# Mamba fill: how W_out is loaded, where x_dbl is summed, and who subtracts in delta

## The chip, the cores and the metric

The kernel runs on one core of a Trainium2 chip. The metric is the device time of one execution in microseconds (us), as the median of several runs. The core has TensorE (PE, with its weight loads PEld), VectorE (DVE), ScalarE (ACT), GpSimd (POOL) and SyncE (SP). DMAs are issued by an engine and carried out by 16 DMA engines beside it. Each engine works through its own instructions in order, and the engines wait for one another on semaphores.

## The reference, cut to what matters

One layer with three residual parts: cross attention, a Mamba block, and a mixture of experts. Only the Mamba block is touched. Its core, with 16 sequences of 64 rows (1024 tokens), model width 512, inner width 1024, state 16 and rank 64:

```python
xz = x @ W_in
x_e, z = jnp.split(xz, 2, axis=-1)
xc = silu(conv(x_e, conv_w) + conv_b)        # causal, 4 taps, per channel
x_dbl = xc @ W_x
delta_r, Bmat, Cmat = x_dbl[..., :64], x_dbl[..., 64:80], x_dbl[..., 80:]
delta = jax.nn.softplus(delta_r @ W_dt + b_dt)
deltaA = jnp.exp(delta[..., None] * A[None, None])
deltaB_x = delta[..., None] * Bmat[:, :, None, :] * xc[..., None]
H = associative_scan(combine, (deltaA, deltaB_x), axis=1)
y = jnp.einsum('bldn,bln->bld', H, Cmat) + xc * D
out = (y * silu(z)) @ W_out
```

## The kernel before, in words

The 1024 tokens are cut into NQ = 4 quarters of QT = 256 columns, the 1024 inner channels into JD = 8 units of 128 partitions. For each quarter there is a fill, which makes xc, the gate, B, C and delta of the quarter, and a run of 8 x 16 = 128 steps, each with one scan on DVE. `quarters(slot, step)` writes the order out by hand: it goes through 128 slots T for each quarter q, calling `slot(q, T)` (the fill of quarter q) and `step(q - 1, j, n)` (a step of the quarter before). So the fills of quarters 1 to 3 lie between the steps of the quarter before. The fill of quarter 0 has no steps to lie between, and all engines do nothing else while it runs. Every engine walks through the same slots, so the slot numbers fix the order of an engine's instructions, and semaphores do the rest.

The fill of a quarter, unit by unit (UNIT = 8 slots apart):

- SP loads the two 128-column blocks of W_in that unit u needs (`load_win`, L869, 2 x 256 KB) into one of two buffers. The load of unit u+2 waits for the end of unit u's z product (`z_mm`).
- PE makes the x product (4 row blocks, 8 instructions, slots 0 to 3 of the unit) into `bank_x` and the z product (slots 4 to 7) into `bank_z`, both at L955 in `project`.
- ACT copies x into a padded row (`pad_x`, L1045) and makes four scaled taps (`conv`, L1056 and L1061). POOL adds them (`add_tap`, L920), ACT takes a tanh (`tanh_x`), and DVE makes xc (`gate_x`, L1151, slot GATE_X = 19). `gate_z` (L1156) makes the gate from the z product.
- At slots XDBL = 76 to 79, behind all eight units, PE sums x_dbl = W_x * xc over the units in `bank_x` (`x_dbl`, L967, 16 instructions). ACT copies it out at XCP = 84 (L1114). SP stores B and C to memory and loads them back, broadcast to all partitions, as four quarters `bc_in[0..3]` of 1 MB (L904).
- From D0 = 86, every DUNIT = 4 slots, the softplus as max(v, 0) + log(1 + exp(-|v|)): PE makes v of a unit in one of two banks, `bank_d` or `bank_z[0]` (L987). ACT takes |v| (L1081) and exp(-|v|) (L1087). DVE makes max(v, 0) (`positive`, L1164) and takes from it the rounding rest of 1 + exp(-|v|): (1 + e) - 1 in `log_rest` part 0 (L1172), minus e in part 1 (L1175), the subtract from delta in part 2 (L1182). The buffer of the rest, `spc`, is one. At LOG = 122 ACT takes the logarithm of all eight units in one instruction (L1117), and at SUM = 125 and 126 DVE adds it to delta in two halves (L1203).
- Then the steps: `prepare` makes delta * xc (L1213), `drive` times B (L1222), ACT makes exp(delta * A) (L1130), DVE scans (L1257), POOL multiplies with C (L935), PE sums over n (L1023).

At the start of the block POOL issues three loads: W_x (384 KB, L909), W_dt (256 KB, L910) and W_out (2 MB, L911). DVE halves W_out at slot D0 of quarter 0, in two instructions (L1189).

Of the kernel before, what the change touches and what calls it, by code (L numbers as in the profile page):

```python
# [59 lines left out]
def build(nc, a, out, debug=None):  # L60
# [35 lines left out]
    with whole:  # L96
# [660 lines left out]
        with ExitStack() as st:  # L757
# [38 lines left out]
            p_in, wx_in, wdt_in, wo_in = sem("params_in"), sem("wx_in"), sem("wdt_in"), sem("wout_in")  # L796
# [88 lines left out]
            with nc.Block() as block:  # L885
# [22 lines left out]
                def _(pl):  # L908
                    pl.dma_start(Wx[:, :, :], a["L0_attn_W_x"].rearrange("(j p) n -> p j n", p=P)).then_inc(wx_in, 16)  # L909
                    pl.dma_start(Wdt[:, :, :], a["L0_attn_W_dt"].rearrange("r (j p) -> r j p", p=P)).then_inc(wdt_in, 16)  # L910
                    pl.dma_start(Wout[:, :, :], a["L0_attn_W_out"].rearrange("(j p) n -> p j n", p=P)).then_inc(wo_in, 16)  # L911
# [10 lines left out]

                    def slot(q, T):
                        for k in range(TAPS):
                            for u in units(T, ADD[k], UNIT):
                                add_tap(q, u, k)

                    def step(q, j, n):
                        i = (q * JD + j) * N + n
                        if j == 0 and n == 0:  # L930
                            for c4 in range(N // 4):
                                pl.wait_ge(bc_in[c4], 16 * q + 16)
# [8 lines left out]
                def _(pe):  # L941
# [18 lines left out]
                    def x_dbl(q, js):  # L960

                        if js[0] == 0:
                            pe.wait_ge(xs, 2 + JD * (q + 1))
                            pe.wait_ge(x_cp, 1 + JD * (q + 1))
                            pe.wait_ge(wx_in, 16)
# [6 lines left out]
                    def slot(q, T):  # L972
# [4 lines left out]
                        if 0 <= T - XDBL < JD // 2:  # L977
# [23 lines left out]
                    def out_part(q, t, js):  # L1001

                        if js[0] == 0:
                            pe.wait_ge(yo, 2 + JD * (q + 1))
                            pe.wait_ge(wo_ok, 1)
# [29 lines left out]
                def _(act):  # L1035
# [68 lines left out]
                    def slot(q, T):  # L1104
# [6 lines left out]
                        if T == XCP:  # L1111
                            act.wait_ge(bc_mm, q + 1)
                            for r in (slice(0, R), slice(R, R + 2 * N)):
                                act.activation(xdbl[r, q % 2, :], bank_x[r, 0:QT], ACT.Copy).then_inc(bc_cp, 1)  # L1114
                        if T == LOG:
# [20 lines left out]
                def _(dve):  # L1136
# [30 lines left out]
                    def log_rest(q, u, part):  # L1167
                        U, uu, dl = JD * q + u, uq(q)[:, u, :], delta[:, q % 2, u, :]
                        if q == 0 and part == 0:
                            dve.wait_ge(u_ok, U + 1)  # L1170
                            dve.wait_ge(part_ok, U + 1)
                            last["rest"] = c.count(dve.tensor_scalar(spc[:, :], uu, 1.0, -1.0, ALU.add, ALU.add))  # L1172
                        elif q == 0 and part == 1:
                            dve.wait_ge(chain, last["rest"])
                            last["rest"] = c.count(dve.tensor_tensor(spc[:, :], spc[:, :], uu, ALU.subtract))  # L1175
# [8 lines left out]
                    def slot(q, T):  # L1184
                        if q == 0 and T == D0:
                            dve.wait_ge(wo_in, 16)
                            for h in range(2):
                                w = Wout[:, JD // 2 * h:JD // 2 * (h + 1), :]
                                c.count(dve.tensor_scalar(w, w, 0.5, None, ALU.mult))  # L1189
                            dve.wait_ge(chain, c.base + c.k)  # L1190
                            dve.sem_inc(wo_ok, 1)
# [3 lines left out]
                        for what, first, every, parts in ((gate_z, GATE_Z, UNIT, 1), (gate_x, GATE_X, UNIT, 1), (log_rest, D0 + 6, DUNIT, 3 if q == 0 else 2)):  # L1195
# [3 lines left out]
                        if T in (SUM, SUM + 1):  # L1199
                            dve.wait_ge(ln_ok, q + 1)  # L1200
# [4 lines left out]
                    def prepare(q, j):  # L1205
# [3 lines left out]
                        if j == 0:  # L1209
                            dve.wait_ge(dl_ok, 2 * q + 2)  # L1210
                            for c4 in range(N // 4):
                                dve.wait_ge(bc_in[c4], 16 * q + 16)
# [3 lines left out]
                    def drive(q, j, n):  # L1216
                        i = (JD * q + j) * N + n
                        if n == 0:
                            dve.wait_ge(chain, last["dx"])
                        if i >= NX:  # L1220
# [720 lines left out]
```

## Time and profile before

| | us |
|---|---|
| median of 3 runs | 1834.29 (1831.9 to 1838.06) |
| the profiled execution, its own time | 1838.3 |
| its span, first to last instruction | 1836.5 |
| Mamba block, fill of quarter 0 (from the first product at 732.24 to the first scan at 801.21) | 69.0 |
| Mamba block, steps (801 to 1360) | 559 |

All times below are microseconds from the start of the span. "x(u)" and "z(u)" are the two products of unit u of quarter 0. In a timeline row, the time in square brackets is how long the engine sat idle before the row, and what ended that. Instructions of one engine overlap a little, so the distance between two starts is what one of them costs in a row of many.

### The profile page before, as it was taken

The numbers are of one execution on the slowest core, as the hardware profiler recorded it, in microseconds if no ns is written. First come the engines' busy times: TensorE is split into PE (matmuls) and PEld (weight loads), VectorE is DVE, ScalarE is ACT, GpSimd is POOL, SyncE is SP. The second block draws the span as 40 slices with busy tenths as digits, with TensorE's granted clock in tenths as the row PEclk, the third lists the DMA queues.
The fourth block names the chain that finished last, engine by engine and source line by source line (L and its number), as shares of the span: only waits on it lengthen the run. The fifth ranks groups of instructions, "written<-read, shape, count | busy, mean of one in ns | idle before, by whom it ended". The sixth has DMA issues, their size and how long they took to land. (4 is left out here: it accounts for less than half of the span.)

```text
span 1836.5 us, 27615 instructions
## 1 busy us (share of the span) xinstructions
PE 1666.9 (91%) x7746; PEld 1269.7 (69%) x7746; DVE 1373.5 (75%) x2450; ACT 1091.6 (59%) x1995; POOL 597.0 (33%) x775
## 2 busy tenths in 40 slices
PE   6899999999999997779789879878885999999998
PEld 4488888888888885546457447534454788888886
DVE  4255546555554655189999999999986999999996
ACT  2644444444444443467667666665543888888886
POOL 0100000000000001348779778767743122222231
PEclk9899999999999998879989989989997999999999
DMA  6011111121114001432202202200038266454110
GB/s 212 24 47 47 47 46 46 49 89 46 46 46 144 0 1 29 148 116 60 103 17 65 104 12 59 92 1 1 1 93 294 83 233 217 156 167 165 24 29 1
DMA packets 90466, 144.95 MB, mean 79 GB/s; under 512 B 9616, under 2 KB 42528, under 8 KB 90384
## 3 DMA queue, kind: packets, MB, share of 16 engines
q1 hardware_dynamic: 84736, 132.47, 21.4%
q0 software_dynamic: 5648, 11.55, 2.8%
q8 instruction: 32, 0.52, 0.1%
q14 instruction: 50, 0.41, 0.1%
HBM read 216.83 MB, written 29.66 MB: 134 GB/s over the span
## 5 line engine op out<-in xcount | busy, mean ns | idle before, releaser
L935 POOL TENSOR_TENSOR state_C<-state,BC_rows 128x256 f32<-128x256 f32 x512 | 388.9, 760 | 146.9 <-DVE state L1257 133.2
L1023 PE MATMUL bankY<-state_C,ident 128*128 128x256 f32 x1024 | 340.6, 424 | 76.7 <-POOL state_C L935 74.7
L1257 DVE TENSOR_TENSOR_SCAN state<-dA,bank_dx 128x256 f32<-128x256 f32 x512 | 346.5, 677 | 16.2 <-issue 7.8
L1023 PEld LDWEIGHTS bankY<-state_C,ident 128*128 128x128 f32 x1024 | 177.5, 197 | 213.6 <-POOL state_C L935 192.7
L1130 ACT ACTIVATE dA<-delta,channel_params 128x252 f32<-128x252 f32 x512 | 247.4, 499 | 95.7 <-DVE state L1257 94.0
L668 DVE TENSOR_REDUCE neg_max<-bankS 128x1 f32<-128x512 f32 x128 | 88.3, 691 | 213.5 <-PE bankS L531 208.1
L1222 DVE TENSOR_TENSOR bank_dx<-bank_dx,BC_rows 128x256 f32<-128x256 f32 x512 | 211.4, 413 | 1.1
L865 POOL DMA_DIRECT2D channel_params<-in_L_attn_A_log x1 | 0.9, 930 | 627.0 <-POOLq L496 627.0
L267 PE MATMUL bankJ<-Wv_HL,ctxT_HL 128*128 128x512 f32 x768 | 195.1, 404 | 1.5 <-DVE ctxT_HL L280 1.5
L267 PE MATMUL bankJ<-ctxT_HL,Wk_HL 128*128 128x512 f32 x768 | 192.2, 399 | 0.0
L267 PEld LDWEIGHTS bankJ<-Wv_HL,ctxT_HL 128*128 128x128 f32 x768 | 144.4, 193 | 32.4 <-issue 1.9
L292 ACT ACTIVATE K_stacked<-bankJ,bk 64x512 fp32r<-64x512 f32 x128 | 87.4, 683 | 132.3 <-PE bankJ L267 130.7
L267 PEld LDWEIGHTS bankJ<-ctxT_HL,Wk_HL 128*128 128x128 f32 x768 | 139.6, 188 | 27.4
L617 ACT ACTIVATE prob<-bankS,neg_max 128x512 f32<-128x512 f32 x128 | 88.1, 688 | 95.0 <-DVE neg_max L668 93.8
L1749 PE MATMUL bankB<-weight_pieces_HL,slot_rowsT_HL 128*128 128x512 f32 x552 | 136.2, 404 | 4.4 <-DVE weight_pieces_HL L1868 3.0
L1771 PE MATMUL bankOut<-weight_pieces_HL,hiddenT_HL 128*128 128x512 f32 x552 | 136.7, 403 | 2.3 <-ACT xnT_then_slot_buffers L1815 2.3
L549 PE MATMUL bankO<-V,probT 128*128 128x64 f32 x1024 | 129.9, 270 | 0.0
L1749 PE MATMUL bankA<-weight_pieces_HL,slot_rowsT_HL 128*128 128x512 f32 x552 | 128.9, 389 | 0.0
L549 PEld LDWEIGHTS bankO<-V,probT 128*128 128x128 f32 x1024 | 127.1, 194 | 1.3
L1749 PEld LDWEIGHTS bankB<-weight_pieces_HL,slot_rowsT_HL 128*128 128x128 f32 x552 | 105.1, 194 | 26.7 <-DVE weight_pieces_HL L1868 3.2
L1771 PEld LDWEIGHTS bankOut<-weight_pieces_HL,hiddenT_HL 128*128 128x128 f32 x552 | 101.5, 190 | 28.5 <-DVE weight_pieces_HL L1868 5.7
L1868 DVE TENSOR_TENSOR weight_pieces_HL<-Woe,weight_pieces_HL 128x1024 fp32r<-128x1024 f32 x92 | 108.3, 1219 | 15.7 <-ACT weight_pieces_HL L1804 15.7
(254 smaller groups left out, 2829.2 us busy)
## 6 DMA issues: line engine op xcount, KB each, us to landing
Ve<-in_L_ffn_V SPq DMA_DIRECT2D x24, 2048.0 KB
We<-in_L_ffn_W SPq DMA_DIRECT2D x24, 2048.0 KB
Woe<-in_L_ffn_W_out SPq DMA_DIRECT2D x24, 2048.0 KB
slot_rows_scratch<-zeros SPq DMA_DIRECT2D x65, 258.0 KB, 7.3
ctx_rows<-in_ctx SPq DMA_DIRECT2D x16, 1024.0 KB, 6.7
Win<-in_L_attn_W_in SPq DMA_DIRECT2D x64, 256.0 KB, 3.1
BC_rows<-bc_scratch SPq DMA_DIRECT2D x16, 1024.0 KB, 10.5
xnT_then_slot_buffers<-slot_rows_scratch SPq DMA_DIRECT2D x23, 258.0 KB, 2.6
```

The lines of the kernel that those rows point to most:

```text
L267: mm = pe.matmul(bankJ[u % 2][:, :], lhs, rhs, start=(k == l == r == 0), stop=(k == KD - 1 and l == 1))
L549: mm = pe.matmul(bankO[:, u, :], probT[:, u % 2, k, :], V[:, b, k, 64 * u:64 * u + 64], start=(k == 0), stop=(k == KC - 1))
L617: act.activation(prob[:, u % 2, :], bankS[u % 2][:, :], ACT.Exp, bias=nmax[:, b, u:u + 1], accum_out=rsum[:, b, u:u + 1]).then_inc(s_exp, 1)
L668: dve.tensor_reduce(nmax[:, b, u:u + 1], bankS[u % 2][:, :], AX.X, ALU.max, negate=True).then_inc(s_max, 1)
L935: pl.tensor_tensor(hc[:, n % 4, :], hs[:, n % 4, :], BC[:, q % 2, 1, n, :], ALU.mult).then_inc(hc_ok, 1)
L1023: pe.matmul(bankY[j % 2][:, 0:QT], ident[:, :], hc[:, n % 4, :], start=False, stop=(n == N - 1)).then_inc(y_mm, 1)
L1130: act.activation(batches(dA[:, i % NA, :])[:, :, 1:S], batches(delta[:, q % 2, j, :])[:, :, 1:S], ACT.Exp, scale=chan[:, j, n:n + 1]).then ...
L1222: last["bx"][n] = c.count(dve.tensor_tensor(bx[i % NX], dx, BC[:, q % 2, 0, n, :], ALU.mult))
L1257: dve.tensor_tensor_scan(hs[:, n % 4, :], dA[:, i % NA, :], bx[i % NX], 0.0, ALU.mult, ALU.add).then_inc(sc, 1)
L1749: mm = pe.matmul(bank[h][:, :], xT[:, b, l, k, :], ring[:, k, r, 512 * h:512 * h + 512], start=(k == l == r == 0), stop=(k == KD - 1 and l ...
L1771: mm = pe.matmul(bankO[:, :], yT[:, l, j, :], ring[:, c, r, 512 * h:512 * h + 512], start=(j == l == r == 0), stop=(j == JF - 1 and l == 1))
L1868: dve.tensor_tensor(ring[:, k, 1, :], whole_piece(m, buf[m == O_], k), ring[:, k, 0, :], ALU.subtract).then_inc(lo, 1)
```

## The change

In quarter 0 alone (and in the waits that follow from it):

- W_out is loaded in four parts of 512 KB with a semaphore each. POOL issues part u (u = 0 to 3) behind the third tap of unit u, and the load of W_dt behind the third tap of unit 4. Only the load of W_x stays at the start. DVE halves each part on its own, two units later, at slots GATE_X + 1 + 2 * UNIT + 8u.
- x_dbl is summed unit by unit: the two instructions of unit u stand on PE at slot GATE_X + 8u, which is between x(u+2) and z(u+2). Since `bank_x` takes the x products meanwhile, the sum is held in `bank_d`, the bank of dt.
- The last of DVE's three instructions for the rest, the subtract from delta, goes to POOL (`subtract_rest`), behind a new semaphore `rest_ok`. The rest has two buffers (`spc` and `xD` in turn); DVE's part 0 of unit u waits until POOL has subtracted unit u-2.
- The logarithm is taken in two halves of four units, each waiting for its own four subtracts. DVE's two sums wait for one half each.
- POOL and DVE wait for a quarter of B and C (`bc_in[n // 4]`) at the step that first needs it, and no longer for all four at the first step.

```diff
@@ gpsimd
                     pl.dma_start(Wx[:, :, :], ...).then_inc(wx_in, 16)
-                    pl.dma_start(Wdt[:, :, :], ...).then_inc(wdt_in, 16)
-                    pl.dma_start(Wout[:, :, :], ...).then_inc(wo_in, 16)
+                    def subtract_rest(u):
+                        pl.wait_ge(rest_ok, u + 1)
+                        pl.tensor_tensor(delta[:, 0, u, :], delta[:, 0, u, :], (spc, xD)[u % 2][:, :],
+                                         ALU.subtract).then_inc(part_ok, 1)
                     def slot(q, T):
                         for k in range(TAPS):
                             for u in units(T, ADD[k], UNIT):
                                 add_tap(q, u, k)
+                                if q == 0 and k == TAPS - 1 and u < JD // 2:
+                                    h = slice(2 * u, 2 * u + 2)
+                                    pl.dma_start(Wout[:, h, :], ...[:, h, :]).then_inc(wo_in[u], 16)
+                                if q == 0 and k == TAPS - 1 and u == JD // 2:
+                                    pl.dma_start(Wdt[:, :, :], ...).then_inc(wdt_in, 16)
+                        if q == 0:
+                            for u in units(T, D0 + 8, DUNIT):
+                                subtract_rest(u)
@@ tensor, x_dbl
-                        if js[0] == 0:
+                        if q == 0:
+                            pe.wait_ge(xs, 2 + js[-1] + 1)
+                            pe.wait_ge(wx_in, 16)
+                        elif js[0] == 0:
...
-                            mm = pe.matmul(cols(bank_x, R + 2 * N), Wx[:, j, :], xc[:, q % 2, j, :],
+                            mm = pe.matmul(cols(bank_x if q else bank_d, R + 2 * N), Wx[:, j, :], xc[:, q % 2, j, :],
@@ tensor, slot
-                        if 0 <= T - XDBL < JD // 2:
+                        if q == 0:
+                            for u in units(T, GATE_X, UNIT):
+                                x_dbl(0, (u,))
+                        elif 0 <= T - XDBL < JD // 2:
@@ scalar, slot
-                        if T == LOG:
+                        if T == LOG and q == 0:
+                            for h in range(2):
+                                v = uq(0)[:, JD // 2 * h:JD // 2 * (h + 1), :]
+                                act.wait_ge(part_ok, 1 + JD // 2 * (h + 1))
+                                act.activation(v, v, ACT.Ln, bias=1.0).then_inc(ln_ok, 1)
+                        elif T == LOG:
@@ vector, log_rest
                         if q == 0 and part == 0:
                             dve.wait_ge(u_ok, U + 1)
-                            dve.wait_ge(part_ok, U + 1)
+                            if u > 1:
+                                dve.wait_ge(part_ok, U)
...
-                            last["rest"] = c.count(dve.tensor_tensor(spc[:, :], spc[:, :], uu, ALU.subtract))
+                            dve.tensor_tensor(rest, rest, uu, ALU.subtract).then_inc(rest_ok, 1)
@@ vector, slot
-                        if q == 0 and T == D0:
-                            dve.wait_ge(wo_in, 16)
...
+                        if q == 0:
+                            for u in units(T, GATE_X + 1 + 2 * UNIT, UNIT):
+                                if u < JD // 2:
+                                    dve.wait_ge(wo_in[u], 16)
+                                    w = Wout[:, 2 * u:2 * u + 2, :]
+                                    dve.tensor_scalar(w, w, 0.5, None, ALU.mult).then_inc(wo_ok, 1)
...
-                            dve.wait_ge(ln_ok, q + 1)
+                            dve.wait_ge(ln_ok, q + 2 if q else 1 + T - SUM)
```

## Rows read from the trace of the kernel before

**Rows 1.** Steps: us; PE, PEld, DVE, ACT, POOL busy; PEclk; DMA share, GB/s.

```profile
801.00:1360.00 559.00, 482.10 (x1692) 303.29 (x1692) 541.10 (x1200) 357.17 (x822) 435.35 (x584) 0.95 0.13 44
```

**Rows 2.** Timeline of PE in the fill: start, us, engine, line, operation.

```profile
737.50 1.89 PE L955 MATMUL bank_z<-xnT,Win 128*128 128x256 f32 x8
745.93 3.78 PE L955 MATMUL bank_x<-xnT,Win 128*128 128x256 f32 x8 [6.54 <-DMA Win<-in_L_attn_W_in]
...
756.11 1.99 PE L955 MATMUL bank_x<-xnT,Win 128*128 128x256 f32 x8 [0.40 <-DMA Win<-in_L_attn_W_in]
...
767.68 1.99 PE L955 MATMUL bank_x<-xnT,Win 128*128 128x256 f32 x8 [0.20 <-DMA Win<-in_L_attn_W_in]
...
774.94 5.38 PE L967 MATMUL bank_x<-xc,Wx 128*96 128x256 f32 x16 [3.54 <-DVE xc L1151]
781.18 0.70 PE L987 MATMUL bank_dt<-x_dbl,Wdt 64*128 64x256 f32 x2 [0.87 <-ACT x_dbl L1114]
...
788.83 1.22 PE L987 MATMUL bank_dt<-x_dbl,Wdt 64*128 64x256 f32 x2 [0.36 <-DVE delta L1164]
```

**Rows 3.** Busy time by stretches of 2 us, columns as in rows 1.

```profile
742.00:744.00 2.00, 0.00 (x0) 0.00 (x0) 0.00 (x0) 0.00 (x0) 0.00 (x0) 1.00 1.08 350
744.00:746.00 2.00, 0.07 (x1) 0.07 (x1) 0.00 (x0) 0.00 (x0) 0.00 (x0) 0.60 1.05 263
```

**Rows 4.** DMA issues in the fill, median us to landing.

```profile
Wout<-in_L_attn_W_out POOLq DMA_DIRECT2D x1, 2048.0 KB, 10.9
```

**Rows 5.** Line L869 (W_in), issued 735.5 to 738, then 753 to 757.

```profile
DMA to landing us min/median/max: 8.2/8.7/9.2
DMA to landing us min/median/max: 2.8/3.0/3.6
```

**Rows 6.** Timeline of DVE, fill of quarter 0.

```profile
774.46 0.43 DVE L1151 SCALAR_TENSOR_TENSOR xc<-tanh,conv_sum 128x256 f32<-128x256 f32 x1 [0.95 <-ACT tanh L1073]
...
783.20 0.42 DVE L1175 TENSOR_TENSOR log_rest<-log_rest,yz 128x256 f32<-128x256 f32 x1
...
783.94 0.41 DVE L1182 TENSOR_TENSOR delta<-delta,log_rest 128x256 f32<-128x256 f32 x1
784.46 0.29 DVE L1172 TENSOR_SCALAR log_rest<-yz 128x256 f32<-128x256 f32 x1
784.79 0.43 DVE L1175 TENSOR_TENSOR log_rest<-log_rest,yz 128x256 f32<-128x256 f32 x1
...
794.67 0.42 DVE L1175 TENSOR_TENSOR log_rest<-log_rest,yz 128x256 f32<-128x256 f32 x1
...
797.53 2.36 DVE L1203 TENSOR_TENSOR delta<-delta,yz 128x1024 f32<-128x1024 f32 x2 [1.98 <-ACT yz L1117]
...
801.21 0.69 DVE L1257 TENSOR_TENSOR_SCAN state<-dA,bank_dx 128x256 f32<-128x256 f32 x1
```

**Rows 7.** Timeline of ACT, logarithm to first exponential of the fill.

```profile
792.62 1.28 ACT L1117 ACT_TABLE_LOAD   x1
795.59 1.91 ACT L1117 ACTIVATE yz<-yz 128x2048 f32<-128x2048 f32 x1 [1.69 <-DVE delta L1182]
798.79 0.51 ACT L1094 ACTIVATE xc_D<-xc,channel_params 128x256 f32<-128x256 f32 x1 [1.29 <-DVE delta L1203]
799.32 1.28 ACT L1130 ACT_TABLE_LOAD   x1
```

**Rows 8.** DVE and POOL at the same time, timeline 814 to 819.

```profile
815.61 0.63 DVE L1213 TENSOR_TENSOR bank_dx<-delta,xc 128x256 f32<-128x256 f32 x1
...
815.22 0.73 POOL L920 TENSOR_TENSOR conv_sum<-conv_sum,tap_product 128x256 f32<-128x256 f32 x1
...
815.90 0.91 POOL L935 TENSOR_TENSOR state_C<-state,BC_rows 128x256 f32<-128x256 f32 x1
```

**Rows 9.** DVE line L161, before the fill: ns of one, min/median/max.

```profile
L161 DVE TENSOR_SCALAR state<-xres,row_mv,n_rstd x8: 546/546/947, 723.3 to 729.3; 128x512 f32<-128x512 f32 x8
```

**Rows 10.** Landing of the loads of B and C of quarter 0 (four).

```profile
DMA to landing us min/median/max: 6.8/9.9/13.0
```

More of the change, by code:

```diff
@@ L794, in build @@
             dx, bx = bank_dx[0][:, 0, :], [bank_dx[(i + 1) // 2][:, (i + 1) % 2, :] for i in range(NX)]
-            p_in, wx_in, wdt_in, wo_in = sem("params_in"), sem("wx_in"), sem("wdt_in"), sem("wout_in")
+            p_in, wx_in, wdt_in = sem("params_in"), sem("wx_in"), sem("wdt_in")
+            wo_in = [sem(f"wout_in{i}") for i in range(JD // 2)]
+            rest_ok = sem("log_rest_ready")
             win_in = [sem(f"win_in{i}") for i in range(2)]
@@ L1113, in slot @@
                             for r in (slice(0, R), slice(R, R + 2 * N)):
-                                act.activation(xdbl[r, q % 2, :], bank_x[r, 0:QT], ACT.Copy).then_inc(bc_cp, 1)
-                        if T == LOG:
+                                act.activation(xdbl[r, q % 2, :], (bank_x if q else bank_d)[r, 0:QT],
+                                               ACT.Copy).then_inc(bc_cp, 1)
+                        if T == LOG and q == 0:
[4 more added lines that the diff above has]
+                        elif T == LOG:
                             act.wait_ge(part_ok, 1 + JD * (q + 1))
@@ L1170, in log_rest @@
                             dve.wait_ge(u_ok, U + 1)
-                            dve.wait_ge(part_ok, U + 1)
-                            last["rest"] = c.count(dve.tensor_scalar(spc[:, :], uu, 1.0, -1.0, ALU.add, ALU.add))
-                        elif q == 0 and part == 1:
+                            if u > 1:
+                                dve.wait_ge(part_ok, U)
+                            last["rest"] = c.count(dve.tensor_scalar((spc, xD)[u % 2][:, :], uu, 1.0, -1.0,
+                                                                     ALU.add, ALU.add))
+                        elif q == 0:
+                            rest = (spc, xD)[u % 2][:, :]
                             dve.wait_ge(chain, last["rest"])
-                            last["rest"] = c.count(dve.tensor_tensor(spc[:, :], spc[:, :], uu, ALU.subtract))
+                            dve.tensor_tensor(rest, rest, uu, ALU.subtract).then_inc(rest_ok, 1)
                         elif part == 0:
@@ L1184, in slot @@
                     def slot(q, T):
-                        if q == 0 and T == D0:
-                            dve.wait_ge(wo_in, 16)
[L1187 to L1191, printed above, removed]
+                        if q == 0:
[4 more added lines that the diff above has]
+                                    dve.tensor_scalar(w, w, 0.5, None, ALU.mult).then_inc(wo_ok, 1)
                         if q == 0:
@@ L1194, in slot @@
                                 positive(u)
-                        for what, first, every, parts in ((gate_z, GATE_Z, UNIT, 1), (gate_x, GATE_X, UNIT, 1), (log_rest, D0 + 6, DUNIT, 3 if q == 0 else 2)):
+                        for what, first, every, parts in ((gate_z, GATE_Z, UNIT, 1), (gate_x, GATE_X, UNIT, 1), (log_rest, D0 + 6, DUNIT, 2)):
                             for part in range(parts):
@@ L1219, in drive @@
                             dve.wait_ge(chain, last["dx"])
+                        if j == 0 and n % 4 == 0:
+                            dve.wait_ge(bc_in[n // 4], 16 * q + 16)
                         if i >= NX:
```

16 lines of the change are left out of this document (7 added, 9 removed).

## The prediction, made before the changed kernel ran

> **What bounds the kernel now.** I read the busy time by stage first. In the 559 us of steps DVE is busy for 541.10 [rows 1], so the steps run at DVE's pace and no other engine's gain would shorten them. The change removes nothing from DVE there. What it touches is the fill of quarter 0, the 69.0 us ahead of the first scan, in which no step runs and every wait counts in full. For that stretch I read the timelines of the engines beside each other and looked for the wait that ends last at each point. Four stretches stand out.
>
> First, PE ends z(1) at 737.50 + 1.89 = 739.39 and starts x(2) at 745.93, after 6.54 us of waiting for W_in [rows 2]. The loads of W_in for unit 2 were issued at the end of z(0) and took 8.2 and 9.2 us to land, against about 3.0 us for later ones [rows 5]. What differs is that the 2 MB of W_out were in flight, 10.9 us to landing [rows 4], with the DMA engines busy all the time at 350 GB/s [rows 3]. Second, the clock fell in that idle time, to 0.60 and then to the lower of its two levels (1.2 GHz), after it had been at the upper one (2.4 GHz) [rows 3], so that x(2) took 3.78 us where x(4) took 1.99 [rows 2]. Third, behind the last xc (774.46) stands the whole of x_dbl, 5.38 us [rows 2, 6]. Fourth, the softplus: DVE needs 784.79 - 783.20 = 1.59 us per unit [rows 6], then ACT's logarithm of all units (1.91 us), then both sums (2.36 us), and only then the first scan at 801.21 [rows 6, 7]. From the first dt product (781.18) to the first scan it is 20.03 us [rows 2, 6].
>
> **The change, part by part.**
>
> W_out in parts. Without the 2 MB, W_in of unit 2 should land as later loads do: the pair is issued at the end of z(0), two products of some 1.7 us before 739.39, at about 736, and the second of the pair lands some 3.0 to 3.6 us after its issue [rows 5]. I put x(2) at 739.9 in place of 745.93: 6.0 us. Then x(2) to x(7) took 767.68 - 745.93 = 21.75 us, of which the first two products ran at the lower clock. Undisturbed, a unit took (767.68 - 756.11) / 3 = 3.86 us [rows 2]. PE gets x_dbl into each unit, two instructions at 1.89 / 8 = 0.24 us [rows 2], some 0.45; with the loads still a little late on top I take 4.2 a unit, 5 x 4.2 = 21.0. Now parts 0 to 3 are in flight beside the W_in of units 3 to 6. One part is 512 KB, 1.5 us at 350 GB/s [rows 3]. It can cost a unit nothing (it fits in the gaps between W_in loads) or all 1.5 us (it goes ahead of W_in). I take 0.4, since a part is issued about 1 us before the W_in load and overlaps it only partly: 4 x 0.4 = 1.6. Gain of the loop: 21.75 + 6.0 - 21.0 - 1.6 = 5.2, with ends 6.8 (no cost) and 0.8 (1.5 each).
>
> The Trainium skill ("DMA: Bandwidth & Descriptors", Queues, rings and completion order) says that each DMA engine takes turns between queue rows packet by packet. As W_out comes in rows of 2 KB and W_in in rows of 512 B, that leans to the dear end. The trace agrees so far as W_in waited almost until W_out had landed [rows 4, 5]. By it alone the loop would gain 0.8 us and not 5.2.
>
> What is queued behind what: POOL's issue of a part stands behind the third tap of its unit, and ahead of the first tap of the next unit, for which POOL sits idle. DVE's wait for a part stands ahead of `gate_z` and `gate_x` of the next unit, but two units (over 8 us) after the issue. The four halvings have half the operands of a sum at L1203 of the same size (2.36 / 2 = 1.2 us [rows 6]) and lie in idle time of DVE, as does the load of W_dt in that of POOL. If that cover were gone, they would cost at most 1.2 us a unit for four units, 4.8. The x_dbl product of unit u waits for `gate_x(u)`, which comes a little after x(u+1), a whole unit earlier: no wait.
>
> x_dbl unit by unit. Behind the last xc two instructions are left out of 16. At the lower clock that is 2 x 3.78 / 8 = 0.95 us, at the upper 0.47 [rows 2]. Since PE idles before it, I take 0.95: the gain is 5.38 - 0.95 = 4.4, at best 4.9. In return PE no longer warms up on 16 instructions: the first dt product took 0.70 us, at the lower clock 1.22 [rows 2]. That costs 0.5, or nothing.
>
> The subtract on POOL. DVE loses its third instruction. Counted from the start of part 1 of a unit, DVE is free for the next part 0 after 783.94 - 783.20 = 0.74, and part 1 follows 784.79 - 784.46 = 0.33 later: 1.07 a unit [rows 6]. But POOL now works 0.73 us beside it. The trace shows what that does [rows 8]: L1213 on DVE, with two operands in SBUF, took 0.63 us beside an add on POOL from 815.22 to 815.95, where a like instruction alone takes 0.41 [rows 6], and POOL's next, at 815.90, took 0.91 in place of 0.73. Each waits until the other is done. DVE's effective start was 815.61 + 0.63 - 0.41 = 815.83, 0.12 before POOL's end. So: part 1 starts at 0 and ends at 0.42, POOL runs from 0.50 to 1.23, part 0 of the next unit starts in effect at 1.11, part 1 at 1.44. That is 1.45 us a unit, against 1.59 before. Part 0 is a tensor_scalar; that such a one waits too is seen only faintly, in L161, whose first of eight took 0.947 and not 0.546 us [rows 9], while POOL was issuing loads. The ends are 1.12 (only part 1 waits, for an instant) and 1.6 (POOL's next instruction is held as well).
>
> The Trainium skill ("SBUF — State Buffer", Who interferes with whom) states this as a lock: a tensor_scalar in a two-port mode, or a VectorE instruction with two SBUF inputs beside a GpSimd one that reads SBUF, blocks the other fully. The trace agrees [rows 8]. By that rule the gain of moving the subtract is 0.14 us a unit; without it, it would be 0.52.
>
> The logarithm in halves. Counting from the first dt product, part 1 of unit 0 starts at 783.20 - 781.18 = 2.02 [rows 2, 6], of unit 7 at 2.02 + 7 x 1.45 = 12.2; POOL's last subtract ends at 13.4. ACT's table load (1.28 us [rows 7]) follows the last exponential; before, it began at 792.62 - 781.18 = 11.4 [rows 2, 7], now some 0.14 a unit sooner, at about 10.8, so half 0 runs from 12.1 to 13.1 (half of 1.91), half 1 from 13.45 to 14.45. DVE's first sum (1.2) ends at 14.5, held until POOL is done, the second at 15.7. ACT then has scale_xc (0.51), a table load (1.28) and the first exponential (0.51): 14.55 to 16.9. The first scan comes at 16.95 in place of 20.03: 3.1 us for the softplus as a whole. With 1.12 a unit the same count gives 15.6 (4.4). If the first sum goes ahead of POOL's last subtract, and holds it for 0.9, with 1.6 a unit, it gives about 19.0 (1.0).
>
> B and C by quarter: nothing. The four loads land at most 13.0 us after their issue [rows 10], that is about 15 to 16 us after the first dt product, and the first scan comes 17 us after it. It would begin to be worth something if the softplus shrank by over 1 us more.
>
> Sum: 5.2 + 4.4 + 3.1 - 0.5 = 12.2 us. The profiled execution took 1838.3 us, its span 1836.5; 1838.3 - 12.2 = 1826.1. It lies 4.0 above the median of the runs, 1834.29, from which the forecast is 1822. All of it carries through, as what follows (the steps at DVE's pace, and the experts) is started by the end of the fill and by nothing that has a time of its own.
>
> **The rivals.** (a) POOL and DVE don't hold each other, and the parts of W_out fit in the gaps: 6.8 + 4.9 + 4.4 = 16.1, or 1818. Against it: the two did hold each other [rows 8]. (b) Everything shared goes the dear way: each part of W_out ahead of W_in, and POOL's subtract hindering DVE: 0.8 + 4.4 + 1.0 - 0.5 = 5.7, or 1828.6. Against it: a part is a quarter of what held W_in before. (c) The change doesn't do what it says: W_in for unit 2 was late for another reason (W_x in short rows, or its own queue), so x(2) stays late and the loop only gets the 5 x 0.45 us of x_dbl: -2.2 + 4.4 + 3.1 - 0.5 = 4.8, or 1829.5. Against it: the late load landed just after W_out did [rows 4, 5]. (d) Slower: the small waits for W_in in each unit, now with W_out beside them, let PE's clock fall to the lower level and it stays there through the loop. A unit's products then take 2 x 3.78 less some overlap, 7.1, plus 0.9 for x_dbl, 8.0 and not 4.2: 3.8 us a unit. Over six units that is 23, so 23 - 12 = 11 us slower, 1845. It decides from 12.2 / 3.8, some three units on. Against it: the clock fell only in an idle time of 6.54 us [rows 2, 3], and units with waits of 0.20 to 0.40 kept 1.99 us a product [rows 2].
>
> **How the numbers follow.** The forecast has 60 in 100, (a) 15, (b) 12, (c) 8, (d) 5. A measurement of this kernel tells about 0.3% from no change, 5.5 us. The forecast, (a) and half of (b) are faster by more: 0.80. The other half of (b) and (c) lie within it, with a little of the forecast's own tail: 0.15. Slower: 0.05. The range goes from (a), less 2 us for the spread of the runs (1831.9 to 1838.06), to (b) and (c) plus 1: 1816 to 1830.5.
>
> **What the profile after would show.** x(2) starts within 1 us of the end of z(1), at the upper clock, or the first step is wrong. Units 3 to 6 follow at 4.2 to 4.6 us with waits on W_in under 1 us; waits over 1.5 us mean (b). Only two x_dbl instructions lie behind the last xc. In the softplus, DVE's part 1 comes every 1.45 us, with part 0 at about 0.6 us and not 0.29; at 1.1 us, rival (a) is right there. First scan 17 us after the first dt product. A PE clock at half through the loop means (d). The forecast falls if any of these is off by over 3 us, or if the steps behind the fill take longer than 559 us.

## The result, and the profile after

The changed kernel took 1820.63 us (median of 4 runs, 1818.85 to 1821.86), the kernel before, beside it, 1835.95 (1831.9 to 1838.06). The ratio is 0.9916, with a 95% interval of 0.9898 to 0.9933: 15.3 us less, between 12.3 and 18.7. A later set of runs gave 0.9929 (0.9903 to 0.9956): 1821.33 against 1833.85, 12.5 us less. The forecast was 1822 with a gain of 12.2.

The spans of the two profiled executions differ by 19.4 us (1836.5 and 1817.1). Only part of this is the change. Cut at the first product x(0), the first scan and the last scan:

| stretch, us | before | after | difference |
|---|---|---|---|
| up to x(0) (attention) | 732.24 | 730.86 | 1.4 |
| fill, x(0) to first scan | 68.97 | 55.53 | 13.4 |
| steps, first to last scan | 553.4 | 553.7 | -0.3 |
| last scan to the end (experts) | 481.9 | 477.0 | 4.9 |

The experts' stretch is the same code in every kernel of this study and took 477.0 to 482.0 us in fourteen profiled executions, so its 4.9 us are spread and not the change. The fill is what the change moved, and all comparisons below are of the fill and its pieces, each from one profiled execution. A second profiled execution of the changed kernel has a fill of 57.34 us, 11.6 us under that before; why is said below the table of experiments.

The timeline of PE after (columns as in [rows 2]):

```profile
730.86 1.97 PE L970 MATMUL bank_x<-xnT,Win 128*128 128x256 f32 x8 [1.55 <-ACTq L1056]
...
736.12 1.89 PE L970 MATMUL bank_z<-xnT,Win 128*128 128x256 f32 x8
738.38 1.99 PE L970 MATMUL bank_x<-xnT,Win 128*128 128x256 f32 x8 [0.38 <-DMA Win<-in_L_attn_W_in]
740.21 0.59 PE L984 MATMUL bank_dt<-xc,Wx 128*96 128x256 f32 x2
...
744.18 1.99 PE L970 MATMUL bank_x<-xnT,Win 128*128 128x256 f32 x8 [1.65 <-DMA Win<-in_L_attn_W_in]
...
756.89 1.99 PE L970 MATMUL bank_x<-xnT,Win 128*128 128x256 f32 x8 [0.53 <-DMA Win<-in_L_attn_W_in]
...
760.88 1.89 PE L970 MATMUL bank_x<-xnT,Win 128*128 128x256 f32 x8
...
768.02 0.67 PE L984 MATMUL bank_dt<-xc,Wx 128*96 128x256 f32 x2 [2.67 <-DVE xc L1177]
769.56 0.74 PE L1007 MATMUL bank_dt<-x_dbl,Wdt 64*128 64x256 f32 x2 [0.86 <-ACT x_dbl L1134]
```

x(2) follows z(1) after 0.38 us of waiting, where it was 6.54, and every product of the loop runs at the upper clock. The two x_dbl instructions stand in each unit, and only two lie behind the last xc. One wait is left that is long: 1.65 us at x(3). The stretches of loop, softplus and steps (columns as in [rows 1]) show the granted clock, 1.00 in the loop and 0.64 behind it:

```profile
732.00:764.20 32.20, 29.64 (x134) 24.51 (x133) 8.38 (x20) 21.21 (x53) 20.10 (x26) 1.00 0.66 201
764.20:784.80 20.60, 11.94 (x27) 5.32 (x26) 14.13 (x29) 13.93 (x28) 7.96 (x11) 0.64 0.68 230
784.80:1344.00 559.20, 483.30 (x1691) 305.54 (x1692) 541.10 (x1202) 357.99 (x823) 434.57 (x584) 0.95 0.13 44
```

DVE in the softplus, which answers to [rows 6]:

```profile
767.54 0.42 DVE L1177 SCALAR_TENSOR_TENSOR xc<-tanh,conv_sum 128x256 f32<-128x256 f32 x1 [0.95 <-ACT tanh L1093]
...
771.62 0.43 DVE L1204 TENSOR_TENSOR log_rest<-log_rest,yz 128x256 f32<-128x256 f32 x1
771.96 0.48 DVE L1190 TENSOR_SCALAR delta<-bank_z,channel_params 128x256 f32<-128x256 f32 x1
772.35 0.64 DVE L1199 TENSOR_SCALAR xc_D<-yz 128x256 f32<-128x256 f32 x1
773.03 0.43 DVE L1204 TENSOR_TENSOR xc_D<-xc_D,yz 128x256 f32<-128x256 f32 x1
...
786.39 0.69 DVE L1285 TENSOR_TENSOR_SCAN state<-dA,bank_dx 128x256 f32<-128x256 f32 x1
```

and POOL beside it:

```profile
772.12 0.72 POOL L926 TENSOR_TENSOR delta<-delta,log_rest 128x256 f32<-128x256 f32 x1 [5.06 <-DVE log_rest L1204]
...
782.00 0.73 POOL L926 TENSOR_TENSOR delta<-delta,xc_D 128x256 f32<-128x256 f32 x1 [0.69 <-DVE xc_D L1204]
```

Part 0 (L1199) takes 0.64 us and not 0.29 as soon as POOL subtracts beside it, and part 1 (L1204) comes every 773.03 - 771.62 = 1.41 us. ACT, which answers to [rows 7]:

```profile
779.89 0.42 ACT L1107 ACTIVATE yz<-yz 128x256 f32<-128x256 f32 x1
780.33 1.28 ACT L1140 ACT_TABLE_LOAD   x1
781.62 2.19 ACT L1140 ACTIVATE yz<-yz 128x1024 f32<-128x1024 f32 x2
783.97 0.51 ACT L1114 ACTIVATE xc_D<-xc,channel_params 128x256 f32<-128x256 f32 x1 [0.16 <-DVE delta L1231]
784.50 1.28 ACT L1156 ACT_TABLE_LOAD   x1
```

From the last exponential (779.89) to the first scan at 786.39 it is 6.50 us, in which ACT hardly stops. This chain of ACT, with the first sum on DVE inside it, is what ends last now.

### The profile page after: what moved, and what is told of

Its sections match the earlier page's. It is cut to its first block and busy times, and to the rows that moved or that the text cites. A ratio compares the mean times of both kernels' runs of the same rounds, so it can differ in the third digit from the quotient of the medians.

```text
span 1817.1 us, 27622 instructions
## 1 busy us (share of the span) xinstructions
PE 1660.4 (91%) x7746; PEld 1265.8 (70%) x7746; DVE 1372.4 (76%) x2444; ACT 1090.2 (60%) x1996; POOL 607.2 (33%) x786
```

## The experiments

Every experiment is one edit of the changed kernel, except where it says otherwise. The pieces are: the fill; x(7), its start after x(0); "tail", from the first dt product to the first scan. The first dt product took 0.70 to 0.74 us in some executions and 1.22 in others, as PE's clock fell just ahead of it or just behind. The tail is then about 0.5 us longer, so that is a column of its own.

| kernel | x(7) | last xc to first dt | first dt | tail | fill | steps |
|---|---|---|---|---|---|---|
| before | 35.44 | 6.72 | 0.70 | 20.03 | 68.97 | 553.4 |
| changed | 30.02 | 2.02 | 0.74 | 16.83 | 55.53 | 553.7 |
| W_out at the start | 36.33 | 2.02 | 0.70 | 16.78 | 61.80 | 553.4 |
| x_dbl at the end | 28.39 | 6.73 | 0.70 | 16.79 | 58.97 | 553.9 |
| no subtract | 29.58 | 2.51 | 1.22 | 16.26 | 55.02 | 552.6 |
| subtract on DVE | 29.88 | 2.02 | 0.70 | 17.58 | 56.15 | 554.1 |
| logarithm whole | 30.06 | 2.01 | 1.22 | 19.31 | 58.05 | 553.6 |
| rest in PSUM | 28.86 | 2.51 | 1.22 | 16.53 | 54.68 | 552.6 |
| W_out one unit later | 29.27 | 2.51 | 1.22 | 17.32 | 56.32 | 553.5 |
| all of B, C at first step | 30.87 | 2.36 | 1.22 | 17.42 | 57.32 | 553.6 |
| W_out parts alone (on before) | 28.43 | 7.88 | 0.70 | 19.65 | 63.01 | 553.4 |
| W_out in the steps | 28.92 | 2.51 | 1.22 | 17.32 | 55.52 | 556.6 |
| W_out in the steps, rest in PSUM | 28.33 | 2.14 | 1.22 | 16.53 | 53.67 | 556.1 |
| changed, again | 31.86 | 2.02 | 0.70 | 16.79 | 57.34 | 553.4 |

In "changed, again" and in "all of B, C" the clock was still low at x(0), which took 3.21 and 3.11 us and not 1.97. That puts all that follows 1.7 to 1.8 us later and has nothing to do with an edit.

The loop itself is not the same in every execution either. Seven of these executions share the changed kernel's loop to the letter (changed twice, no subtract, subtract on DVE, logarithm whole, rest in PSUM, all of B and C). From the start of x(2) to the start of x(7) they take 21.34 to 22.57 us, 22.1 in the mean, and the wait for W_in at x(3) is anything from nothing to 1.65 us. A difference in x(7) of about 1 us between two single executions is therefore not shown to come from the edit.

**W_out at the start.** The loads of W_out and W_dt back to where they were (W_out still in four parts), the halvings left in their places:

```diff
                     pl.dma_start(Wx[:, :, :], ...).then_inc(wx_in, 16)
+                    pl.dma_start(Wdt[:, :, :], ...).then_inc(wdt_in, 16)
+                    for i in range(JD // 2):
+                        h = slice(2 * i, 2 * i + 2)
+                        pl.dma_start(Wout[:, h, :], ...[:, h, :]).then_inc(wo_in[i], 16)
...
-                                if q == 0 and k == TAPS - 1 and u < JD // 2: ...
```

> The changed kernel, but W_dt and the four parts of W_out are loaded at the start of the block again, right behind W_x. Theory (the W_out transfer is what held the W_in of unit 2, and PE's clock fell in that wait): x(2) starts 13 to 14 us after x(0), not 7.5; x(2) itself takes over 3 us; the fill, from x(0) to the first scan, grows from 55.5 to about 61.5 us. Rival (W_in of unit 2 was late for another reason, such as W_x): x(2) stays at 7.5 to 8.5 us and the fill at 55 to 56.5 us.

```profile
743.58 3.78 PE L968 MATMUL bank_x<-xnT,Win 128*128 128x256 f32 x8 [5.67 <-DMA Win<-in_L_attn_W_in]
```

The wait for W_in is back (5.67 us), the lower clock too (3.78 us), and the fill is 6.3 us longer. W_x is loaded in both kernels alike, so rival (c) of the prediction falls. W_dt went back with W_out and was not tried alone; it is 256 KB beside 2 MB, and in the kernel before it had landed 5.0 us after its issue at 733.1, nearly 8 us ahead of x(2). What held W_in is the W_out transfer. Cutting it into parts does little by itself (5.67 us of waiting, where the uncut load gave 6.54); the parts have to be issued later.

**W_out parts alone, on the kernel before.** x_dbl, subtract and logarithm as before:

```diff
-                        if q == 0:
-                            for u in units(T, GATE_X, UNIT):
-                                x_dbl(0, (u,))
-                        elif 0 <= T - XDBL < JD // 2:
+                        if 0 <= T - XDBL < JD // 2:
...
-                        if q == 0:
-                            for u in units(T, D0 + 8, DUNIT):
-                                subtract_rest(u)
...
-                                act.wait_ge(part_ok, 1 + JD // 2 * (h + 1))
-                                act.activation(v, v, ACT.Ln, bias=1.0).then_inc(ln_ok, 1)
```

> The kernel before with one part of the change alone: W_out and W_dt loaded and halved in parts (and B and C waited for by quarter); x_dbl at the end, the subtract on DVE, the logarithm in one piece. Theory (this part takes the wait of unit 2 and the lower clock out of the loop, whatever the rest does): x(7) starts at 28.4 us after x(0), not 35.4, and the fill is about 62 us, not 69.0. Rival (the gain of the loop needs the other parts): the fill stays over 66 us.

```profile
767.37 6.54 PE L981 MATMUL bank_dt<-xc,Wx 128*96 128x256 f32 x16 [3.91 <-DVE xc L1166]
774.77 0.70 PE L1001 MATMUL bank_dt<-x_dbl,Wdt 64*128 64x256 f32 x2 [0.87 <-ACT x_dbl L1128]
```

x(7) is 7.0 us sooner, as expected to a tenth. The fill is 1 us over the expectation because the 16 instructions of x_dbl took 6.54 us, not 5.38: more of them ran at the lower clock. This part alone (with B and C by quarter, which were left in) brings 6.0 of the 13.4 us.

**x_dbl at the end.**

```diff
-                            pe.wait_ge(xs, 2 + js[-1] + 1)
+                            pe.wait_ge(xs, 2 + JD)
...
-                        if q == 0:
-                            for u in units(T, GATE_X, UNIT):
-                                x_dbl(0, (u,))
-                        elif 0 <= T - XDBL < JD // 2:
+                        if 0 <= T - XDBL < JD // 2:
```

> The changed kernel, but all 16 instructions of x_dbl stand behind the last xc again (still in the bank of dt). Theory (the two instructions per unit lengthen a loop that PE now bounds): the end grows by 4.7 us, the loop from x(2) to x(7) shrinks by up to 5 x 0.43 = 2.2 us, so the fill goes from 55.5 to about 58 us. Rival (the two instructions hide behind waits for W_in): the loop stays, and the fill goes to about 60.2 us.

Behind the last xc 4.7 us come back, and x(7) is 1.6 us sooner, with two instructions less on PE in every unit. x(7) to the last xc takes 0.4 us more. The fill is 3.4 us longer, between the 2.5 of the theory and the 4.7 of the rival: the two instructions are partly hidden. From x(2) to x(7) this kernel takes 20.78 us, as W_out parts alone does, which has no x_dbl in the loop either, against 21.34 to 22.57 with them. So they cost the loop 0.6 to 1.8 us, where PE needs 5 x 0.43 = 2.15 for them.

**No subtract, and the subtract on DVE.** The first leaves the subtract out altogether, the second gives it back to DVE with one buffer:

```diff
-                        pl.tensor_tensor(delta[:, 0, u, :], delta[:, 0, u, :], (spc, xD)[u % 2][:, :],
-                                         ALU.subtract).then_inc(part_ok, 1)
+                        pl.sem_inc(part_ok, 1)
```

```diff
-                        if q == 0:
-                            for u in units(T, D0 + 8, DUNIT):
-                                subtract_rest(u)
...
-                            dve.tensor_tensor(rest, rest, uu, ALU.subtract).then_inc(rest_ok, 1)
+                        elif q == 0 and part == 1:
+                            dve.wait_ge(chain, last["rest"])
+                            last["rest"] = c.count(dve.tensor_tensor(spc[:, :], spc[:, :], uu, ALU.subtract))
```

> The changed kernel without the subtract: POOL only counts the semaphore on, so delta keeps the rounding rest in it. Theory (POOL's subtract holds DVE's part 0 back): part 0 takes 0.29 us in every unit, the distance of two part 1 falls from 1.41 to 1.15 or 1.2 us, and from the first dt product to the first scan it is about 14.6 us, not 16.8. Rival (PE at its lower clock and the chain through ACT set 1.41 us): the distance stays at 1.4 us, only the last subtract (0.8) goes, 16.0 us.

> The changed kernel with the subtract back on DVE and one buffer for the rest. Theory (moving it gained only 0.18 us a unit, since the two engines hold each other): the distance of two part 1 is 1.59 us, plus 1.3 over seven units, less 0.35 as the last subtract comes sooner on DVE: 17.7 us from the first dt product to the first scan, not 16.8. Rival (the move is what shortened the softplus from 20.0 to 16.8): 19.5 to 20 us.

DVE of the kernel without the subtract:

```profile
776.05 0.42 DVE L1203 TENSOR_TENSOR log_rest<-log_rest,yz 128x256 f32<-128x256 f32 x1
776.39 0.48 DVE L1189 TENSOR_SCALAR delta<-bank_z,channel_params 128x256 f32<-128x256 f32 x1
776.83 0.29 DVE L1198 TENSOR_SCALAR xc_D<-yz 128x256 f32<-128x256 f32 x1
777.16 0.42 DVE L1203 TENSOR_TENSOR xc_D<-xc_D,yz 128x256 f32<-128x256 f32 x1
...
778.35 0.42 DVE L1203 TENSOR_TENSOR log_rest<-log_rest,yz 128x256 f32<-128x256 f32 x1
```

Part 0 is back at 0.29 us in every unit, and two part 1 of one bank lie (778.35 - 776.05) / 2 = 1.15 us apart. So POOL's subtract was what stretched part 0, and the lower clock of PE alone would have allowed 1.15. But the tail is only 0.6 us shorter (1.1 if the late first dt is taken off), where 2.2 was expected: that part of the theory missed. With DVE out of the way ACT's chain remains. From the start of the last exponential to the first scan it takes 6.48 us here, 6.50 in the changed kernel and 6.49 with the rest in PSUM. With the subtract on DVE part 1 comes every 1.59 us and the tail is 0.8 us longer. Moving the subtract gained that 0.8, and the rival falls, by which it made most of the 3.2 us of the tail.

**Logarithm whole.**

```diff
-                        if T == LOG and q == 0:
-                            for h in range(2):
-                                v = uq(0)[:, JD // 2 * h:JD // 2 * (h + 1), :]
-                                act.wait_ge(part_ok, 1 + JD // 2 * (h + 1))
-                                act.activation(v, v, ACT.Ln, bias=1.0).then_inc(ln_ok, 1)
-                        elif T == LOG:
+                        if T == LOG:
```

> The changed kernel with the logarithm in one piece and both sums behind it. Theory (ACT's chain behind the last exponential sets the first scan): the logarithm (1.91 us) starts at POOL's last subtract, some 13.2 us after the first dt product, the first sum ends at 16.3, then scale_xc, table load and first exponential: 18.7 us from the first dt product to the first scan, not 16.8. Rival (the second half waits for the last subtract anyway, so the halves gain nothing): 16.8 to 17.2 us.

```profile
783.94 1.91 ACT L1138 ACTIVATE yz<-yz 128x2048 f32<-128x2048 f32 x1 [1.15 <-POOL delta L926]
787.14 0.51 ACT L1114 ACTIVATE xc_D<-xc,channel_params 128x256 f32<-128x256 f32 x1 [1.29 <-DVE delta L1226]
```

The tail is 19.31 us, 18.8 with the late first dt taken off, as the theory had it. ACT waits 1.15 us for POOL's last subtract and 1.29 us for the first sum; in halves the one is filled by the first half and the other by the second. Of the tail's 3.2 us the halves bring 2.0, the largest share.

**Rest in PSUM.** Everything is computed; part 0 writes into a bank that is free in the fill:

```diff
-                            last["rest"] = c.count(dve.tensor_scalar((spc, xD)[u % 2][:, :], uu, 1.0, -1.0,
+                            last["rest"] = c.count(dve.tensor_scalar(cols(bankY[u % 2]), uu, 1.0, -1.0,
...
-                            dve.tensor_tensor(rest, rest, uu, ALU.subtract).then_inc(rest_ok, 1)
+                            if u > 1:
+                                dve.wait_ge(part_ok, U)
+                            dve.tensor_tensor(rest, cols(bankY[u % 2]), uu, ALU.subtract).then_inc(rest_ok, 1)
```

> The changed kernel, but part 0 of the rest writes into a free PSUM bank (bankY), and part 1 reads it from there, so part 1 has one operand in SBUF; everything is still computed. Theory (an instruction of DVE from SBUF to SBUF, or with two operands in SBUF, and POOL's subtract hold each other, one that touches PSUM is not held): part 0 takes 0.3 to 0.5 us, the distance of two part 1 falls from 1.41 to 1.15 or 1.25 us, and from the first dt product to the first scan it is about 16.0 us, not 16.8, as ACT's chain behind the last exponential stays. Rival (POOL slows any instruction of DVE, or the chain over PE sets the pace): part 1 every 1.4 us and 16.8 us.

```profile
773.36 0.42 DVE L1204 TENSOR_TENSOR xc_D<-bankY,yz 128x256 f32<-128x256 f32 x1
773.70 0.47 DVE L1190 TENSOR_SCALAR delta<-bank_dt,channel_params 128x256 f32<-128x256 f32 x1
774.09 0.42 DVE L1197 TENSOR_SCALAR bankY<-yz 128x256 f32<-128x256 f32 x1
774.54 0.42 DVE L1204 TENSOR_TENSOR log_rest<-bankY,yz 128x256 f32<-128x256 f32 x1
```

Part 0 takes 0.42 us in every unit, with POOL subtracting beside it as before, and part 1 comes every 1.18 us. Part 0 at 774.09 lies wholly inside a subtract of POOL (773.86 to 774.59) and is not held now that it writes PSUM; nor is max(v, 0) beside it, which reads PSUM (0.47 us). Part 1 and POOL's subtract overlap by only 0.05 us, so this run says nothing of part 1. The tail is 16.53 us, 16.0 with the late first dt taken off: 0.8 us better than the changed kernel.

**W_out one unit later**, and with it the load of W_dt and the halvings.

```diff
-                                if q == 0 and k == TAPS - 1 and u < JD // 2:
-                                    h = slice(2 * u, 2 * u + 2)
+                                if q == 0 and k == TAPS - 1 and 0 < u <= JD // 2:
+                                    h = slice(2 * u - 2, 2 * u)
...
-                            for u in units(T, GATE_X + 1 + 2 * UNIT, UNIT):
+                            for u in units(T, GATE_X + 1 + 3 * UNIT, UNIT):
```

> The changed kernel with all four parts of W_out, the load of W_dt and the halvings one unit later. Theory (x(3) waited 1.65 us as part 0 went ahead of its W_in, and the later parts fall into gaps): x(3) starts about 11.6 us after x(0), not 13.3, x(7) at 28.3 to 29, not 30.0, and the fill is about 54.2 us, not 55.5. Rival (each part holds up the W_in beside it, wherever it stands): the wait moves to x(4), and the fill stays at 55.5 us.

```profile
751.33 1.99 PE L970 MATMUL bank_x<-xnT,Win 128*128 128x256 f32 x8 [0.48 <-DMA Win<-in_L_attn_W_in]
...
759.97 2.00 PE L970 MATMUL bank_x<-xnT,Win 128*128 128x256 f32 x8 [0.50 <-DMA Win<-in_L_attn_W_in]
```

The wait at x(3) is 0.34 us, but x(5) and x(7) wait 0.48 and 0.50. x(7) is 0.75 us sooner, about half of what was expected, and x(2) to x(7) takes 21.65 us, within the 21.34 to 22.57 of the unedited loop. So this run does not show that a later issue helps the loop at all. What it does show is a cost: the last halving now lies beside the taps of the last unit, which take POOL 2.90 us and not 2.46, and x(7) to the last xc takes 7.22 us, not 6.66. The fill is 0.8 us longer, and the 0.5 of the first dt product is part of that. The theory missed, and so did the rival's wait at x(4).

**All of B and C at the first step.**

```diff
-                        if j == 0 and n % 4 == 0:
-                            dve.wait_ge(bc_in[n // 4], 16 * q + 16)
...
                             dve.wait_ge(dl_ok, 2 * q + 2)
+                            for c4 in range(N // 4):
+                                dve.wait_ge(bc_in[c4], 16 * q + 16)
```

> The changed kernel with all four quarters of B and C waited for at the first step again, by DVE ahead of the first dx and by POOL. Theory (they have landed at that time, or all but the last, which lands up to 13.0 us after its issue, within 0.5 us of the first dx): 16.8 to 17.3 us from the first dt product to the first scan. Rival (the fill is now short enough that the quarters hide most of a late load): over 18 us.

```profile
787.42 0.43 DVE L1242 TENSOR_TENSOR bank_dx<-delta,xc 128x256 f32<-128x256 f32 x1 [0.29 <-DMA BC_rows<-bc_scratch]
```

The first dx waits 0.29 us for the last quarter. The tail is 17.42 us against 17.32 in the two other kernels with the same late first dt and the same pace (W_out one unit later, W_out in the steps): 0.1 us.

**W_out in the steps, alone and with the rest in PSUM.** A try at the two things that were left: POOL issues the four loads at slots 20, 24, 28 and 32 of quarter 1, ACT halves them at slots 74 to 81, and DVE no longer does.

```diff
+                        if q == 1 and T in (20, 24, 28, 32):
+                            i = (T - 20) // 4
+                            pl.dma_start(Wout[:, 2 * i:2 * i + 2, :], ...).then_inc(wo_in[i], 16)
...
+                        if q == 1 and 0 <= T - 74 < JD:
+                            i = T - 74
+                            act.wait_ge(wo_in[i // 2], 16)
+                            act.activation(Wout[:, i, :], Wout[:, i, :], ACT.Copy, scale=0.5).then_inc(wo_ok, 1)
```

> The changed kernel with W_out out of the fill: its four parts are loaded during the steps of quarter 0 and halved there by ACT in eight instructions, none on DVE. Theory (the transfer of the parts costs the loop the waits of 1.65 us at x(3) and 0.53 at x(6)): x(7) starts at 27.8 us after x(0), not 30.0, the fill is 53 to 53.5 us, not 55.5, and the steps stay at 553.7 us. Rival (W_in is late by itself, or ACT's halvings hold the steps): x(7) at 29.5 or later, or the steps longer by over 2 us.

> Both further edits on the changed kernel: W_out loaded and halved during the steps, and part 0 of the rest in PSUM. Theory: 2.2 us from the loop and 0.8 us from the softplus, a fill of 52 to 53 us and a time 3 us under that of the changed kernel. Rival (one of the two is given back in the steps): the time of the changed kernel, within 1 us.

> The changed kernel itself, unedited, as the measure for the run beside it. Theory: 14 to 16 us under the kernel before, and a fill of 55.5 us, or 56.0 where PE's clock falls a little sooner, ahead of the first dt product. Rival (part of the gain was chance of the first runs): less than 12 us.

With W_out alone in the steps the theory missed: x(7) starts at 28.92 us, not 27.8, and the fill is 55.52, that of the changed kernel. x(3) waits 0.68 us for W_in with no part of W_out in flight. From x(2) to x(7) the two kernels without W_out in the fill take 21.38 and 20.61 us, in the mean 21.0, against 22.1 with the parts: all four parts together cost the loop about 1 us, as far as so few executions tell.

With both edits the fill is 53.67 us, the shortest of all (52 to 53 was expected). But the steps take 556.1 (556.6 with W_out alone) and not 553.7 us, and the time is 1822.02 us (ratio 0.9927, 0.9901 to 0.9953), against 1821.33 (0.9929) for the changed kernel beside it: no better. The changed kernel itself gained 12.5 us here, where 14 to 16 was expected and under 12 would have meant the rival. DVE and POOL of the kernel with W_out in the steps show where 2.4 to 2.9 us went:

```profile
818.82 0.69 DVE L1284 TENSOR_TENSOR_SCAN state<-dA,bank_dx 128x256 f32<-128x256 f32 x1 [1.08 <-issue]
...
825.02 2.02 DVE L1182 SCALAR_TENSOR_TENSOR xc<-tanh,conv_sum 128x256 f32<-128x256 f32 x1
```

```profile
823.22 0.73 POOL L939 DMA_DIRECT2D Wout<-in_L_attn_W_out  x1
823.97 2.10 POOL L951 TENSOR_TENSOR state_C<-state,BC_rows 128x256 f32<-128x256 f32 x3
826.03 0.72 POOL L920 TENSOR_TENSOR conv_sum<-conv_sum,tap_product 128x256 f32<-128x256 f32 x1
```

POOL had no room for four issues of 0.73 us. It falls behind, then works without a gap from 823.22 to 826.75, and a `gate_x` with two operands in SBUF takes 2.02 us instead of 0.40. That is 1.6 us. DVE also stood still for 1.08 us before a scan in the same stretch; before the same scan the changed kernel waits 0.40:

```profile
817.23 0.69 DVE L1285 TENSOR_TENSOR_SCAN state<-dA,bank_dx 128x256 f32<-128x256 f32 x1 [0.40 <-DVE bank_dx L1250]
```

That is another 0.7 us, 2.3 together. Counted from the first scan, the kernel is 0.2 us behind the changed one ahead of these two places and 2.5 behind them; the halvings on ACT come later (867.5 to 874.5), and the steps end 2.9 us behind. The rival was right. The time of the rest in PSUM alone was not measured against the changed kernel; 0.8 us would be under 0.05% of it.

## Why the prediction was right, step by step

**What bounds the kernel** was right. The fill gave 13.4 us against 12.2 (11.6 in the second profiled execution), and the steps stayed at DVE's pace: 541.10 us busy before [rows 1] and after.

**The loop** was forecast at 5.2 us and gave 35.44 - 30.02 = 5.4. x(2) came 6.2 us sooner (6.0), and x(2) to x(7) took 22.50 (22.6). One of its signs failed: x(3) waited 1.65 us, where I had said that over 1.5 means rival (b), x(6) 0.53, x(4) and x(5) nothing. W_in for unit 3 landed in up to 5.4 us, that for unit 4 in 3.7:

```profile
DMA to landing us min/median/max: 3.5/4.5/5.4
DMA to landing us min/median/max: 3.2/3.5/3.7
```

But rival (b) priced the loop's gain at 0.8 us, and it was 5.4. The long wait also belongs to this execution and not to the kernel: in "changed, again" x(3) waits 0.58 us and the longest wait, at x(6), is 0.99, while x(2) to x(7) takes the same 22.57 us. Against the kernels without W_out in the fill the four parts cost about 1.1 us (1.6 forecast), and the loop without them takes 21.0 (21.0 forecast). That the sum came out to a tenth is in part luck, as single executions differ by 1.2 us. From the turns that the DMA engines take by the Trainium skill ("DMA: Bandwidth & Descriptors", Queues, rings and completion order) the prediction had worked out the dear end, 1.5 us for every part; no kernel with the parts in the loop paid 6 us for the four, and the measurement decides.

**The halvings and the issues** were costed at nothing under DVE's and POOL's idle time. That held: a halving took 0.69 us, under the 1.2 allowed for it. But their cover was thinner than I wrote, as a step was missing: a halving makes POOL's three taps take 2.90 us and not 2.46. This stayed hidden in units 3 to 6, and with the halvings one unit later it no longer did.

**x_dbl** was forecast at 4.4 and gave 6.72 - 2.02 = 4.70; the loop paid its part, already counted. The two last instructions took 0.67 us. At the upper clock, in the loop, they take 0.59, and in four of the other executions 1.17, more than the 0.95 that I took for the lower clock; there the gain is 6.72 - 2.51 = 4.2.

**The clock ahead of dt**, -0.5 us, is the term that missed in this execution: the first dt product took 0.74 us, so nothing was lost. In seven of the eleven executions with two x_dbl instructions behind the last xc it took 1.22, and in none of the three with sixteen. That fits the term, though three is few: whether it is paid changes from execution to execution.

**The softplus** was forecast at 3.1 and gave 3.2, by the steps given: 1.41 us a unit (1.45 forecast, and 0.64 for part 0 where 0.6 was), first scan after 16.83 us (16.95). That POOL's subtract holds DVE, so that the move gains little, is borne out: 1.59 us a unit with the subtract on DVE, 1.41 on POOL, 1.15 without it, 1.18 with the rest in PSUM. The Trainium skill ("SBUF — State Buffer", Who interferes with whom) calls this hold a lock, and the trace agrees: part 0 takes 0.64 us beside POOL's subtract and 0.29 without it. What I had not separated is whose gain it was: of 3.2 us the halves of the logarithm bring 2.0 and the subtract 0.8. The other 0.4 belongs to neither: in the kernel before, DVE waited once for an exponential (0.48 us, at 791.17), and W_out parts alone, with the same softplus, has no such wait and a tail of 19.65 us, not 20.03.

**B and C by quarter** were worth 0.1 us, forecast as nothing.

The parts of the loop and the end, 5.4 + 0.1 + 4.7 + 3.2, make the 13.4. The rest of the 15.3 us between the medians lies within their interval and has no place in the fill or the steps.

## What to carry to other kernels

A prologue in which nothing else runs is worth a look of its own: order its loads by when they are needed, and keep a bulk load from standing in front of the small ones that feed a loop. Look what both engines touch before moving work from DVE to POOL: here, with both working from SBUF, the move gained 0.8 us of the 1.8 that leaving the subtract out would have gained, and a free PSUM bank for the intermediate gave another 0.8. And work that is taken off a waiting stretch has to go where there is room: on a busy POOL four issues of 0.73 us cost the steps 2.4 to 2.9 us. And take more than one execution before a difference of 1 us is read as the effect of an edit.

## What the runs showed of the hardware that was not expected

A DVE instruction with two operands in SBUF sometimes waits for more than the POOL instruction that is running. In the kernel with W_out in the steps, the `gate_x` at 825.02 ended at 827.04, so in effect it began at 827.04 - 0.40 = 826.64, just ahead of POOL's end at 826.75. It had waited through the rest of a run of POOL instructions without a gap, the ends of two products included. The same happened in the kernel with both edits (2.01 us). But beside another run without a gap, one unit earlier, it got in at the end of the first POOL product:

```profile
815.06 0.52 DVE L1182 SCALAR_TENSOR_TENSOR xc<-tanh,conv_sum 128x256 f32<-128x256 f32 x1
```

```profile
814.55 2.30 POOL L951 TENSOR_TENSOR state_C<-state,BC_rows 128x256 f32<-128x256 f32 x3
```

There it lost 0.12 us, and POOL's three products took 2.30 us and not 2.10. In [rows 8], too, DVE got in between two POOL instructions, after 0.22 us. What decides between the two is not shown. For part 0 of the softplus, with POOL idle for 0.69 us in every unit, the wait was 0.35 us.

The granted clock at the start of the fill and ahead of dt is not the same in every execution of one kernel: x(0) of the changed kernel took 1.97 us once and 3.21 in the other execution, with the same work ahead of it, which moved the fill by 1.8 us (55.53 and 57.34). So pieces have to be compared by their own starts, and a difference of 1 us between single executions says little.
